# U loaded by node and turned on TensorE, logits and strips in a written order, products a whole row at a time

## The edit

U comes in one DMA of 128 partitions by 16 nodes by 16 numbers, as the first transfer, in place of four transfers of 64 partitions by 512 nodes from a host array with four copies. ScalarE writes the high parts and VectorE the low parts of it, by node, into a matrix M that lies in A's space for rows 6 on. TensorE turns M a quarter (4 blocks) at a time, and ScalarE copies the result from PSUM to `left` and `right`, VectorE for the first quarter's `right`. GpSimd has no part in this any more. The order of TensorE's work is written out as a string: u a quarter, l logits, s strips, p products, k a turn of a finished part. Logits are spread over the order, every row's products up to row 11 are taken in all three parts at once, and rows 12 to 15 part by part. Row chunks are no longer interleaved between the rows of a group, and VectorE multiplies each chunk right after adding it. The lower bound of the degree is taken on VectorE, not on GpSimd. The loads of x and w_scale sit at other places in the queue.

```diff
-U_BEFORE = {0: (0,), 1: (1, 2, 3)}
-X_AFTER = (5, 9)
+X_AFTER = (1, 6)
...
-ROWS_AHEAD = (7, 8, 7, 6, 6, 7, 6, 6, 6)
-LATE = (0, 1.0, 1.0, 1.0, 0.34, 0.75, 0.5, 0, 1.0)
-ROW0_AT = 28
-BEFORE = (1, 2, 3, 5, 8, 8, 11, 7, 5)
-UPTO = (0, 3, 6, 7, 9, 11, 8, 8, 7)
-SKEW = 0
...
+ORDER = """
+u0 u1 l2 u2 s1 l1 u3 l13 p0 s6 l1 s9 l1 p1 l7 p2
+s5 l3 s8 l1 p3 l5 s4 p4 s7 l1 p5 l2 s3 l3 p6 s6
+p7 p8 s7 p9 s4 p10 s3 p11 s1 p12.0 p13.0 p14.0 p15.0 p12.1 p13.1 k0
+p14.1 p15.1 p12.2 p13.2 k1 p14.2 p15.2 k2
+"""
+DEGREE_LAG = (0, 1, 0, 1, 0, 1, 0, 1, 0, 1, 0, 1, 0, 1, 0, 0)
...
-HELD = 11
-TURNS = (1, 1)
-ROWS_PER_SCALE = (1, 1, 1, 1, 1, 1, 1, 1, 1, 1, 1, 1, 1, 1, 1, 1)
-DEGREE_LAG = (0, 1, 0, 0, 0, 0, 0, 0, 0, 0, 0, 1, 0, 1, 0, 0)
-DEFER = (2, 4, 6, 9, 13, 14, 21, 22)
-EARLY_ADDS = (0,)
...
-    STRIPS = [[(g, j, a, j) for j in range(a + 1, b)] + [(g, j, a, b) for j in range(b, T)]
-              for g, (a, b) in enumerate(GROUPS)]
+    STRIPS = [(g, j, a, min(j, b)) for g, (a, b) in enumerate(GROUPS) for j in range(a + 1, T)]
...
+    tiles_left, strips_left = iter(TILES), iter(STRIPS)
+    for word in ORDER.split():
+        kind, number = word[0], word[1:]
+        if kind == "u":
+            PE_ORDER.append(("quarter", int(number)))
+        elif kind == "l":
+            PE_ORDER += [("logits", next(tiles_left)) for _ in range(int(number))]
+        elif kind == "s":
+            PE_ORDER += [("strip", next(strips_left)) for _ in range(int(number))]
+        elif kind == "k":
+            PE_ORDER.append(("turn", int(number)))
+        elif "." in number:
+            t, k = number.split(".")
+            PE_ORDER.append(("products", (int(k), int(t))))
         else:
-            PE_ORDER += ahead[:n]
-        late = ahead[n:]
-        n, m = 0, 0
-        for i, s in enumerate(STRIPS[g]):
-            PE_ORDER.append(("strip", s))
-            while n < len(pairs) and n * len(STRIPS[g]) < (i + 1 - SKEW) * len(pairs):
-                PE_ORDER.append(pairs[n])
-                n += 1
-            while m < len(late) and m * len(STRIPS[g]) < i * len(late):
-                PE_ORDER.append(late[m])
-                m += 1
-        PE_ORDER += pairs[n:] + late[m:]
-    for k in range(NPARTS):
-        for t in range(min(HELD, row) if k else row, T):
-            PE_ORDER.append(("products", (k, t)))
-            if k and t - HELD == TURNS[k - 1]:
-                PE_ORDER.append(("turn", k - 1))
-    PE_ORDER.append(("turn", NPARTS - 1))
-    FILLS = [(kind, what) for kind, what in PE_ORDER if kind in ("logits", "strip")]
+            PE_ORDER += [("products", (k, int(number))) for k in range(NPARTS)]
...
-        U4_ROW = T - 3
-        U4 = K[:, U4_ROW, :]
...
+        UN = sb("UN", [P, T, RANK])
+        M_ROW = 6
+        M = A[:, a_at(M_ROW):a_at(M_ROW) + T * P].rearrange("p (t m) -> p t m", m=P)
...
+        def u_twice(t0, t1):
+            return UN[:, t0:t1, :].unsqueeze(2).broadcast_to([P, t1 - t0, 2, RANK])
+        def left_parts(low, t0, t1):
+            return M[:, t0:t1, 2 * RANK * low:2 * RANK * (low + 1)].rearrange("p t (g r) -> p t g r", r=RANK)
+        def right_parts(low, t0, t1):
+            return M[:, t0:t1, UR:2 * UR].rearrange("p t (g w r) -> p t g w r", w=2, r=RANK)[:, :, :, low, :]
...
-                if t == U4_ROW:
-                    sp.wait_ge(left_made, 1)
-                    sp.wait_ge(left_made_pool, NQ - 1)
-                    sp.wait_ge(right_made, NQ)
...
+            sp.dma_start(UN[:, :, :], U[:, :, :]).then_inc(u_loaded, 16)
             for c in range(NCH):
-                for q in U_BEFORE.get(c, ()):
-                    sp.dma_start(U4[0:UR, Q * q:Q * (q + 1)], UT[:, Q * q:Q * (q + 1)]).then_inc(u_loaded[q], 16)
...
-            for q in range(1, NQ):
-                own = slice(Q * q, Q * (q + 1))
-                pool.wait_ge(u_loaded[q], 16)
-                pool.wait_ge(mask_made, 6)
-                pool.tensor_scalar(left[0:UR, own], U4[0:UR, own], left_rows[0:UR, 0:1], None, ALU.mult).then_inc(left_high_pool, 1)
-                pool.wait_ge(left_high_pool, q)
-                pool.tensor_tensor(left[0:UR, own], U4[0:UR, own], left[0:UR, own].bitcast(f32), ALU.subtract).then_inc(left_made_pool, 1)
-            def scale_rows(n):
-                a, b = SCALED[n]
-                pool.wait_ge(deg_summed, n + 1)
-                pool.tensor_scalar(deg_c[:, a:b], deg[:, a:b], 2.0 * EPS_DEG, None, ALU.max).then_inc(deg_made, 1)
-                pool.wait_ge(deg_made, n + 1)
-                pool.tensor_tensor(r[:, a:b], deg_c[:, a:b], minus_half[:, 0:1].broadcast_to([P, b - a]), ALU.pow).then_inc(r_made, 1)
-                pool.wait_ge(r_made, n + 1)
-                if n == 0:
+            def scale_row(t):
+                pool.wait_ge(deg_made, t + 1)
+                pool.tensor_tensor(r[:, t:t + 1], deg_c[:, t:t + 1], minus_half[:, 0:1], ALU.pow).then_inc(r_made, 1)
+                pool.wait_ge(r_made, t + 1)
...
-            for q in range(NQ):
-                act.wait_ge(u_loaded[q], 16)
-                own = slice(Q * q, Q * (q + 1))
-                act.activation(right[0:UR, own], U4[0:UR, own], ACT.Copy, scale=low_rows[0:UR, 0:1]).then_inc(right_high, 1)
+            act.wait_ge(u_loaded, 16)
+            for t0, t1 in SPLITS:
+                act.activation(left_parts(0, t0, t1).bitcast(f32r), u_twice(t0, t1), ACT.Copy).then_inc(high_made, 1)
+                act.activation(right_parts(0, t0, t1).bitcast(f32r), u_twice(t0, t1), ACT.Copy).then_inc(high_made, 1)
...
+            def empty(i, kind, what):
                 act.wait_ge(bank_filled, i + 1)
-                if kind == "logits":
+                if kind == "quarter":
+                    own = slice(Q * what, Q * (what + 1))
+                    if what:
+                        act.activation(right[0:UR, own], bank(i)[UR:2 * UR, :], ACT.Copy).then_inc(right_made, 1)
+                    act.activation(left[0:UR, own], bank(i)[0:UR, :], ACT.Copy).then_inc(bank_emptied, 1)
...
-            def left_parts():
-                own = slice(0, Q)
-                dve.wait_ge(u_loaded[0], 16)
-                dve.tensor_scalar(left[0:UR, own], U4[0:UR, own], left_rows[0:UR, 0:1], None, ALU.mult).then_inc(left_high, 1)
-                dve.wait_ge(left_high, 1)
-                dve.tensor_tensor(left[0:UR, own], U4[0:UR, own], left[0:UR, own].bitcast(f32), ALU.subtract).then_inc(left_made, 1)
-            def right_parts(q):
-                own = slice(Q * q, Q * (q + 1))
-                dve.wait_ge(right_high, q + 1)
-                dve.tensor_tensor(right[0:UR, own], U4[0:UR, own], right[0:UR, own].bitcast(f32), ALU.subtract).then_inc(right_made, 1)
+            dve.memset(left[UR:P, :].bitcast(f32), 0.0).then_inc(left_zeroed, 1)
+            dve.wait_ge(u_loaded, 16)
+            for n, (t0, t1) in enumerate(SPLITS):
+                dve.wait_ge(high_made, 2 * n + 1)
+                dve.tensor_tensor(left_parts(1, t0, t1), u_twice(t0, t1), left_parts(0, t0, t1), ALU.subtract).then_inc(low_made, 1)
+                dve.wait_ge(high_made, 2 * n + 2)
+                dve.tensor_tensor(right_parts(1, t0, t1), u_twice(t0, t1), right_parts(0, t0, t1), ALU.subtract).then_inc(low_made, 1)
+            dve.wait_ge(bank_filled, QUARTER_FILLS[0] + 1)
+            dve.tensor_copy(right[0:UR, 0:Q], bank(QUARTER_FILLS[0])[UR:2 * UR, :]).then_inc(right_made_dve, 1)
             def add(c):
...
-            def degrees(n):
-                a, b = SCALED[n]
-                dve.wait_ge(chunk_multiplied, last_scaled[n] + 1)
-                if fills_before_degree(n):
-                    dve.wait_ge(bank_emptied, fills_before_degree(n))
-                dve.tensor_reduce(deg[:, a:b], deg_parts[:, a:b, :], AX.X, ALU.add).then_inc(deg_summed, 1)
-            left_parts()
-            for q in range(NQ):
-                right_parts(q)
-                if q in EARLY_ADDS:
-                    add(EARLY_ADDS.index(q))
...
+            degree_at = [2 * last_chunk[t] + 2 + DEGREE_LAG[t] for t in range(T)]
+            done = 0
             dve.wait_ge(const_made, CONSTS)
-            pending = []
-            done = 0
             for c in range(NCH):
-                if c >= len(EARLY_ADDS):
-                    add(c)
-                pending.append(c)
-                keep = 1 if c in DEFER else 0
-                while len(pending) > keep:
-                    d = pending.pop(0)
-                    multiply(d)
-                    while done < NS and last_scaled[done] + DEGREE_LAG[done] <= d:
-                        degrees(done)
-                        done += 1
-            for n in range(done, NS):
-                degrees(n)
...
+            def quarter(i, q):
+                pe.wait_ge(low_made, 2 if q == 0 else 4)
+                for n in range(QB):
+                    last = pe.transpose(bank(i)[:, blocks(n, n + 1)], M[:, QB * q + n, :], ident[:, :])
+                last.then_inc(bank_filled, 1)
```

(148 more changed lines are left out.)

22 lines of the change are left out of this document (9 added, 13 removed).

## The program it belongs to

```python
def ref(x, W, U, w_scale):                       # x: 2048 x 64 for a batch, W: 2048 x 2048, U: 2048 x 16
    Ws = 0.5 * (W + jnp.swapaxes(W, -1, -2))
    A = jax.nn.sigmoid(U @ U.T)
    K = Ws * A[None, :, :]
    deg = jnp.maximum(K.sum(axis=-1), EPS)
    d = jax.lax.rsqrt(deg)
    K = K * d[:, :, None] * d[:, None, :]
    return w_scale * jnp.einsum('bnm,bmc->bnc', K, x)
...
x = _layernorm(x + ref(x, adj, U, w_scale), axis=-1)
```

## Baseline

| what | before |
|---|---|
| time, median of 3 runs | 96.39 us (96.15 to 96.76) |
| span of the profiled core (slowest of 8) | 94.1 us |
| spans of all cores | 91.2 to 94.1 us |
| TensorE (PE) busy | 70.0 us, 74% |
| VectorE (DVE) busy | 61.5 us, 65% |
| GpSimd (POOL) busy | 52.4 us, 56% |
| ScalarE (ACT) busy | 51.0 us, 54% |
| moved by DMA | 19.49 MB |

### One profiled run, no edit

One profiled execution on the slowest core, in us unless ns is written; L12 is line 12 of the kernel. 1 busy time (PEld: TensorE's weight loads), 2 busy tenths in 40 slices (PEclk: granted clock), 3 DMA queues, 4 the chain that ended last, 5 costly groups with the idle time before them and its releaser, 6 DMA issues.

```text
span 94.1 us, 1378 instructions; the slowest of 8 cores (91.2 to 94.1 us)
## 1 busy us (share of the span) xinstructions
PE 70.0 (74%) x360; PEld 34.1 (36%) x360; DVE 61.5 (65%) x148; ACT 51.0 (54%) x184; POOL 52.4 (56%) x69
## 2 busy tenths in 40 slices
PE   0021669997079999699999999998999999994000
PEld 0010257633024754166442444633532522452000
DVE  3572998694910299997189976777976210399981
ACT  5123959999400898189964546934744761021131
POOL 7302999999910199860407185997948283002650
PEclk9999999999755799999999999999999999999955
DMA  0898999995999999999989999999310000000023
GB/s 18 182 204 213 363 359 320 347 266 131 303 336 335 274 385 307 247 272 297 328 310 240 294 290 269 310 365 344 117 26 3 7 0 0 0 0 0 3 112 112
DMA packets 8392, 19.49 MB, mean 207 GB/s; under 512 B 1088, under 2 KB 2240, under 8 KB 8384
## 3 DMA queue, kind: packets, MB, share of 16 engines
q1 hardware_dynamic: 8384, 19.40, 67.5%
HBM read 18.87 MB, written 0.52 MB: 206 GB/s over the span
## 4 chain that ended last, share of the span: by engine, by line
PE 41%; POOL 31%; DVE 7%; DMA 7%; ACT 6%; issue 3%; SPq 2%; POOLq 0%; DVEq 0%
PE Y L629 26%; PE BANKS L620 11%; POOL left L361 9%; POOL r L372 8%; DMA K<-UT 7%; POOL left L364 6%; POOL deg_c L370 5%; POOL Z L378 3%; ACT K L421 3%; PE BANKS L613 3%; DVE sq_sum L560 1%; PE BANKS L640 1%; ACT A L418 1%; DVE K L493 1%; DVE stats L551 1%
## 5 line engine op out<-in xcount | busy, mean ns | idle before, releaser
L629 PE MATMUL Y<-K,Z 128*64 128x512 f32 (+2 forms) x192 | 36.1, 487 | 4.8 <-POOL Z L378 4.6
L421 ACT ACTIVATE K<-BANKS 128x256 f32<-128x256 f32 (+1 forms) x64 | 23.5, 398 | 12.5 <-PE BANKS L620 12.3
L484 DVE TENSOR_TENSOR K<-K,L 128x640 f32<-128x640 f32 (+7 forms) x25 | 21.8, 883 | 6.2 <-DMA L<-lower 6.2
L613 PE MATMUL BANKS<-right,left 128*128 128x512 f32 (+3 forms) x40 | 17.7, 526 | 10.8 <-DVE right L478 10.4
L418 ACT ACTIVATE A<-BANKS 128x512 f32<-128x512 f32 (+3 forms) x40 | 18.8, 630 | 9.7 <-PE BANKS L613 9.6
L493 DVE CUSTOM_DVE_ANT_0 K<-K,A 128x640 f32<-128x640 f32 (+7 forms) x25 | 22.5, 908 | 1.4
L620 PE MATMUL BANKS<-ident,K 128*128 128x128 f32 x120 | 21.7, 292 | 0.0
L370 POOL TENSOR_SCALAR deg_c<-deg 128x1 f32<-128x1 f32 x16 | 10.2, 636 | 20.6 <-DVE deg L510 20.2
L629 PEld LDWEIGHTS Y<-K,Z 128*64 128x64 f32 x192 | 11.3, 141 | 19.2 <-issue 11.2
L620 PEld LDWEIGHTS BANKS<-ident,K 128*128 128x128 f32 x120 | 13.2, 143 | 13.9 <-ACT K L421 8.7
L372 POOL TENSOR_TENSOR r<-deg_c,minus_half 128x1 f32<-128x1 f32 x16 | 15.3, 959 | 1.3
(11 more groups left out here) (38 smaller groups left out, 26.8 us busy)
## 6 DMA issues: line engine op xcount, KB each, us to landing
K<-upper SPq DMA_DIRECT2D x6, 384.0 KB, 8.6
L<-lower SPq DMA_DIRECT2D x6, 384.0 KB, 10.1
K<-upper SPq DMA_DIRECT2D x7, 320.0 KB, 7.3
L<-lower SPq DMA_DIRECT2D x7, 320.0 KB, 6.8
K<-upper SPq DMA_DIRECT2D x5, 448.0 KB, 10.0
L<-lower SPq DMA_DIRECT2D x5, 448.0 KB, 10.2
K<-upper SPq DMA_DIRECT2D x2, 512.0 KB, 8.2
L<-lower SPq DMA_DIRECT2D x2, 512.0 KB, 9.2
```

What stands on the lines that cost most here:

```text
L421: act.activation(K[:, j, blocks(a, b)], bank(i)[:, blocks(0, b - a)], ACT.Copy, accum_out=deg_parts[:, j, 2 + g:3 + g]).then_inc(bank_empt ...
L484: dve.tensor_tensor(own, own, L[:, c % NL, 0:P * (j1 - j0)], ALU.add).then_inc(dve_added, 1)
L613: pe.matmul(bank(i)[:, blocks(0, j1 - j0)], left[:, blocks(t, t + 1)], right[:, blocks(j0, j1)], start=True, stop=True).then_inc(bank_fill ...
L629: last = pe.matmul(Y[C * h:C * (h + 1), k, 0:n1 - n0, :], Z[:, t, :], columns[:, h, n0:n1, :], start=(t == 0), stop=(t == T - 1))
```

## On the chip

The kernel now needs 4.1% less time.

| what | before | after |
|---|---|---|
| time, median | 96.37 us (96.15 to 96.76) | 92.68 us (92.17 to 95.36) |
| span of the profiled core (slowest of 8) | 94.1 us | 90.6 us |
| spans of all cores | 91.2 to 94.1 us, median 93.25 | 85.5 to 90.6 us, median 86.75 |
| moved by DMA | 19.49 MB | 19.09 MB |

The kernel is faster: ratio 0.9594, 95% interval 0.9509 to 0.9679, 3.7 us by the medians and 3.9 by the ratio. Ratios here leave out every run in which one die was slowed, while medians and ranges in us hold all runs. In the profiled execution the median core's span fell by 6.5 us, the slowest core's by 3.5 (in two more executions of the kernel after, the median core's span was 88.35 and 86.95 us). The metric takes the slowest.

The account below looks back on a forecast made before the run. The prediction took TensorE as the limit once under way, with its start held by GpSimd. Its terms, 5 + 1 - 1.5 - 1.5 = 3 us off 96.4, gave 93.4 us, range 90.4 to 96.8.

Parts of the forecast that it names:

- TensorE is the limit once it is under way, so the end moves by what the start gives back: TensorE, busy 9.99 of 10 us between 40 and 50 us: an earlier start shortens the end equally, barring new waits.
- The start is held by GpSimd: Row 0's degree is summed by 19.38 us, but GpSimd makes `left` until 22.86; products start at 26.39.
- Products 5 us earlier, near 21 us: Row 0's products: GpSimd freed, scale steps take 2.5 us instead of 3.5, so they start about 5 us earlier.
- The wait for U and the clock, 1 us: Early logits: some of their 10.4 us wait for `right` goes and the clock dips less long, together about 1 us gained.
- The 16 transposes of U, 1.5 us lost: On TensorE: 16 more transposes at 0.18 us, 2.9 us, half of it in idle time, so 1.5 us lost.
- Rows 1 and 2 waiting for DMA, 1.5 us: After the earlier start, rows 1 and 2 wait for DMA, already at a share of 0.87; 1.5 us lost.
- The rival, stalls of 5 us by the fixed order: TensorE's fixed order waits for travelling data, 5 us more stalls, about 98 us; chance of slower by over 1% 0.14.

## Afterwards

### Why the prediction was right, and where it was not

The prediction was 93.4 us, 3 us of gain, by an earlier start of row 0's products. The time is 92.68, inside the range, and the start moved the way it said. But it left out a cause as large as the one it named, and its sum came out because other terms were wrong as well: that the number fits is in part luck.

**The cause of the gain.** Two things together, and neither gives it alone. (a) TensorE starts the products about 7 us earlier (19.64 in place of 26.39 us on the profiled cores). With GpSimd kept busy until 23.9 us by idle fills, so that the products started at 25.3 to 26.3 us as in the old kernel, the new kernel took 95.7 us: 0.5% is left of the gain of 4.1% (each against the old kernel on the same chip). That may overstate the start: TensorE then stood idle from 20 to 26 us, where the old order, with 28 logits and not 16 ahead of the products, left it 3.32 us of idling there. (b) TensorE needs less busy time for the same matmuls, since a row's products are taken in one go and strips and logits stand in longer stretches. With the products cut into parts again (somewhat finer than in the old order) and all else new, it took 95.97 us: 0.6% is left of the gain. With whole rows as the only change to the old kernel it took 94.67 us, a gain of 1.6%. The two losses sum to more than the gain, so the parts are not additive. An early start in the old order (U's new way, and x early) gave 1.0%, 95.66 us: there TensorE idled for 2.0 us between 30 and 40 us on the average of the cores, against 0.9 in the old kernel. Why exactly each half is worth so little without the other is not settled by these runs.

**TensorE is the limit once it is under way, so the end moves by what the start gives back.** This is the step that failed. It took TensorE's busy time as fixed. In the new kernel, without its 16 new transposes (4.0 us), it fell from 69.6 to 63.1 us on the average of the cores. With whole rows alone in the old kernel it fell from 69.6 to 67.0, with the parts put back in the new one it rose from 67.1 to 72.1. The prediction read that TensorE was full (9.99 of 10 us) and did not ask what filled it: in the old timeline a row's products took 1.01 + 0.80 + 0.37 us around pairs of strip blocks at 0.37, against 1.87 us and 0.13 us a block in longer stretches after. A busy engine can still give time back when its order changes.

**The start is held by GpSimd.** True, and half of it. Behind it stood a second gate: x's first load landed at 25.07 us in the old kernel, 0.6 us before GpSimd used it. With U's new way alone in the old kernel GpSimd was ready early and waited 3.42 us for x. With x's loads alone put back in the new kernel, GpSimd waited 6.53 us and the time was 94.2 us. The change moved x as well, so the step came out; the prediction never spoke of it. Had x stayed, its 5 us would have been 1 to 2.5: row 0's products started at 25.3 us in place of 26.4 on the slowest core with U's new way alone, and at 23.3 in place of 25.8 on the median core with x's loads put back.

**Products 5 us earlier, near 21 us.** They came at 19.64, 6.75 earlier. By its own terms the estimate was 21.9 (the degree at 19.38 us and 2.5 for two steps), 4.5 earlier. From the degree to the products it took 2.9 us (16.77 to 19.64). But the row's degree too was there earlier, by 2.6 us (16.77 in place of 19.38); the estimate had left it at its old place. VectorE now multiplies the row's last chunk right after adding it, where it used to add a chunk of the next row in between, from 17.20 to 18.29 us. The step off each row's scale (from three on GpSimd to two) is not what did it: with the bound of the degree back on GpSimd the products still started at 16.6 to 19.8 us over the cores, and the time was 92.76 us, in a spread of 3.

**The wait for U and the clock, 1 us.** The logits' wait for `right` fell from 10.4 to 0.8 us, and the transposes of U wait 4.4 us in its place. The granted clock from 20 to 30 us rose from 0.74 to 0.83 on the slowest cores, and row 0's products still took 2.87 us where a row takes 1.87 at the full clock. No run prices this term by itself.

**The 16 transposes of U, 1.5 us lost.** They took 4.2 us, 0.26 each and not 0.18, but between 4.4 and 11.5 us, a stretch in which TensorE still had gaps. Nothing shows that they cost the end anything.

**Rows 1 and 2 waiting for DMA, 1.5 us.** The kind of loss was right, its place and size were not. From 20 to 30 us TensorE was busy 9.91 of 10. The wait came where a faster TensorE overtakes the loads, 40 to 60 us, and it cost twice, as the chain of waits of the profile after shows (start us, us, what):

```profile
45.24 0.75 DVE K L403
...
46.00 7.87 DMA L<-lower
...
55.46 1.53 POOL r L299
...
57.06 1.10 POOL Z L305
...
58.21 5.26 PE Y L539 x24
...
65.10 1.87 PE Y L539 x12
```

and the windows around it (window, length, busy time of PE, PEld, DVE, ACT and POOL, granted clock, DMA share, GB/s):

```profile
55.00:58.00 3.00, 0.84 (x6) 0.43 (x4) 2.90 (x8) 2.01 (x12) 2.46 (x2) 1.00 0.98 329
58.00:61.00 3.00, 2.79 (x8) 1.01 (x10) 2.18 (x6) 0.00 (x0) 1.32 (x3) 0.51 1.02 368
61.00:64.00 3.00, 3.00 (x23) 1.64 (x20) 1.05 (x3) 0.13 (x1) 1.54 (x2) 0.92 0.57 188
```

A transfer took 7.87 us, TensorE did 0.84 us of work in 3, and the two rows of products behind the gap took 5.26 us, at a granted clock of 0.50 (the 1.2 GHz level) until 61.5 us and of 1.00 after that, where two rows take 3.74 at the full clock. By the Trainium skill, "TensorE: Matmul & The Clock Gate", section "Loop structure matters more than you think", a long wait for DMA between matmuls leaves the engine at the lower clock when it resumes; the trace agrees, with 0.50 behind this gap. The core that ended first, at 85.5 us, issued the same load (row chunk of 1024 columns) at 44.11 us, 1.9 us earlier, had it in 5.75 us, and used it at 50.41 without waiting:

```profile
50.41 1.22 DVE L403 TENSOR_TENSOR K<-K,L 128x1024 f32<-128x1024 f32 x1
```

The lag is older than this load. A load of `lower` is issued only when VectorE has emptied one of four buffers (`sp.wait_ge(dve_added, c - NL + 1)`), so a core that falls behind issues late from then on. The slowest core was 2.1 us behind at its third addition, for which it waited until the load had landed (the other core's began at 12.40 us):

```profile
14.50 0.96 DVE L403 TENSOR_TENSOR K<-K,L 128x768 f32<-128x768 f32 x1 [2.33 <-DMA L<-lower]
```

By the fifth addition the cores stood in two groups, at 18.2 to 18.8 us and at 20.6 to 21.5; the first four ended at 85.5 to 86.3 us, the others at 87.2 to 90.6. This is where the median core's 6.5 us became 3.5 us for the slowest: the kernel now follows its loads, and a core whose loads are late shows it. Between 40 and 50 us this core got 288 GB/s and the fastest one 331. What made the early loads slower on four of the cores was not tried. The Trainium skill, "HBM Reference", section "Specifications (TRN2)", says that two cores share a domain's bandwidth; no run here shows who took what from whom.

**The rival, stalls of 5 us by the fixed order.** It had the first strip ahead of U's last quarter, and row 1's products behind a strip of row 2, both in need of data still on their way. TensorE waited 0.94 us for the first strip, at 9.78 us, and started row 1's products at 28.40 us right behind the work before them.

### What to carry to other kernels

Before a forecast takes a full engine's busy time as a constant, read its timeline there: short pieces of different kinds in turn may cost a tenth of a microsecond or more at every change, and putting them together can be worth as much as an earlier start, as here. When one gate ahead of a step is removed, look up when every other input of that step arrives, also those that never showed as a wait. And when a change makes the leading engine faster than its loads, look at the spread of the cores: here the median core moved by 6.5 us in the profiled execution and the slowest, which is the metric, by 3.5.

### What the runs showed of the hardware

- Each change of TensorE between products, strips and logits costs about 0.1 us of busy time. From 77 to 48 changes in the old kernel saved 69.6 - 67.0 = 2.6 us, 0.09 a change; from 44 to 86 in the new one cost 72.1 - 67.1 = 5.0 us, 0.12 a change (means of eight cores). The clock does not explain it: the mean granted clock was 0.945 before and 0.934 with the 48 changes, 0.952 after and 0.947 with the 86. That the next weights are not loaded ahead across a change is a guess: the weight load behind a change starts 0.17 us after the end of the last one (median, in both the kernel before and the one after), while loads of one kind follow each other without a gap; it was not tested.
- The same GpSimd instruction takes very different times. The bound of the degree took 1.16 us when an addition of VectorE started at the same moment, and 0.22 with VectorE nearly idle, in the kernel before:

```profile
22.95 1.09 DVE L484 TENSOR_TENSOR K<-K,L 128x896 f32<-128x896 f32 x1 [1.21 <-DMA L<-lower]
22.95 1.16 POOL L370 TENSOR_SCALAR deg_c<-deg 128x1 f32<-128x1 f32 x1
...
74.67 0.22 POOL L370 TENSOR_SCALAR deg_c<-deg 128x1 f32<-128x1 f32 x1 [1.85 <-DVE deg L510]
```

  The Trainium skill, "SBUF — State Buffer", section "SBUF: two separate sides", has the two engines share a pair of ports as an exclusive lock, held for a whole instruction, also against a VectorE operation with two inputs in SBUF. This trace agrees: the 1.16 us step ends at 24.11, just behind the end of the 1.09 us addition at 24.04. So do all 128 such steps of the eight cores: the 69 that start while VectorE adds or multiplies end 0.07 or 0.08 us behind that instruction, and the 59 others take 0.21 or 0.22 us.
